# Causal attention: two head slots in the two halves of the partitions, matmuls of both passes in alternation

### Which function is being tuned?

```python
q = (x @ Wq).reshape(b, n, H, HD).transpose(0, 2, 1, 3)   # k and v likewise; H = 16, HD = 8, n = 2048
scores = jnp.einsum('bhqd,bhkd->bhqk', q, k) / np.sqrt(HD)
causal = jnp.tril(jnp.ones((n, n), dtype=bool))
scores = jnp.where(causal, scores, -jnp.inf)
attn = jax.nn.softmax(scores, axis=-1)
ctx = jnp.einsum('bhqk,bhkd->bhqd', attn, v)
ctx = ctx.transpose(0, 2, 1, 3).reshape(b, n, d)
return ctx @ Wo + bo
```

### Which lines change?

Each of the four tiles loses its slot dimension: slot 0 lies in partitions 0 to 63, slot 1 in 64 to 127, and a matmul reads 48 (pass 1) or 51 (pass 2) of them. The mask on a diagonal block is added by two matmuls of 64 rows in place of one of 128. Score blocks and units alternate one by one, the values of round r - 2 stand in the middle of round r, and `probs` has four buffers in place of two. The clearing of the four tiles goes; one constant tile more (`eyes`) is loaded. In the diff, small edits that follow from these are left out.

```diff
-    MROW = 64
+    HALF = P // 2
+    MROW = ROWS
...
+    def rows_of(slot, n, first=0):
+
+        return slice(HALF * slot + first, HALF * slot + first + n)
...
-        qA, kA, qB, kB = (sb(name, [P, 2, S], BF16) for name in ("qA", "kA", "qB", "kB"))
+        qA, kA, qB, kB = (sb(name, [P, S], BF16) for name in ("qA", "kA", "qB", "kB"))
         v = sb("v", [P, NT, P])
         v_head = sb("v_head", [P, 2, NT, 32])
-        ident_b = sb("ident_b", [P, P], BF16)
-        masks = sb("masks", [P, 2, P])
-        masks_b = sb("masks_b", [P, 2, P], BF16)
+        eyes = sb("eyes", [P, 2, P])
+        eyes_b = sb("eyes_b", [P, 2, P], BF16)
+        masks = sb("masks", [P, 2, 2, P])
+        masks_b = sb("masks_b", [P, 2, 2, P], BF16)
...
-                    for z in (qA, kA, qB, kB):
-                        nc.vector.memset(z[:], 0.0).then_inc(zeroed, 1)
+                    for base in (0, HALF):
+                        nc.vector.memset(kB[base + 32:base + HALF, :], 1.0).then_inc(zeroed, 1)
                     nc.vector.memset(v_head[:], 0.0).then_inc(zeroed, 1)
                     nc.vector.memset(block_max[:], -3e38)
                     nc.vector.memset(zero[:], 0.0)
-                    dve.wait_ge(zeroed, 5)
-                    nc.vector.memset(kB[MROW:MROW + 3, :, :], 1.0)
+                    dve.wait_ge(zeroed, 3)
                     nc.vector.memset(v_head[:, :, :, HD:2 * HD], 1.0)
...
-            probs = msb("probs", [P, 2, 4, CW])
+            probs = msb("probs", [P, 4, 4, CW])
...
-                            sp.dma_start(dst[0:ROWS, u, :], src).then_inc(a_loaded[u], 16)
+                            sp.dma_start(dst[rows_of(u, ROWS), :], src).then_inc(a_loaded[u], 16)

                     def copy_b(u):
-                        sp.dma_start(qB[0:ROWS, u, :], qA[0:ROWS, u, :]).then_inc(b_loaded[u], 16)
-                        sp.dma_start(kB[0:ROWS, u, :], kA[0:ROWS, u, :]).then_inc(b_loaded[u], 16)
+                        sp.dma_start(qB[rows_of(u, ROWS), :], qA[rows_of(u, ROWS), :]).then_inc(b_loaded[u], 16)
+                        sp.dma_start(kB[rows_of(u, ROWS), :], kA[rows_of(u, ROWS), :]).then_inc(b_loaded[u], 16)
...
-                        if not (first and u == 0 and r < 2):
-                            act.wait_ge(pv_mm, it * (2 * NR) + (NR * u + r - 1))
-                        nc.scalar.activation(probs[:, r % 2, 2 * s:2 * s + 2, :].rearrange("p a n -> p (a n)"),
+                        if not (first and u == 0 and r < 4):
+                            act.wait_ge(pv_mm, it * (2 * NR) + (NR * u + r - 3))
+                        nc.scalar.activation(probs[:, (NR * u + r) % 4, 2 * s:2 * s + 2, :].rearrange("p a n -> p (a n)"),
                                              psum[:, 2 * s:2 * s + 2, :].rearrange("p a n -> p (a n)"),
                                              ACT.Exp, scale=SCALE).then_inc(exp_done, 1)
...
-                                if r == 0 and (u or not first):
+                                if r == 1 and (u or not first):
...
+                    def hide(out, slot, m):
+                        rows = rows_of(slot, HALF)
+                        nc.tensor.matmul(out, eyes_b[rows, 0, :], masks_b[rows, 0, m, :], start=False, stop=False)
+                        return nc.tensor.matmul(out, eyes_b[rows, 1, :], masks_b[rows, 1, m, :], start=False, stop=True)
+
...
-                        mm = nc.tensor.matmul(psum[:, bank, 0:width], qA[:, slot, qt * P:(qt + 1) * P],
-                                              kA[:, slot, kc * CW:kc * CW + width], start=True, stop=not own)
+                        rows = rows_of(slot, ROWS)
+                        mm = nc.tensor.matmul(psum[:, bank, 0:width], qA[rows, qt * P:(qt + 1) * P],
+                                              kA[rows, kc * CW:kc * CW + width], start=True, stop=not own)
                         if own:
-                            mm = nc.tensor.matmul(psum[:, bank, width - P:width], ident_b[:], masks_b[:, 0, :],
-                                                  start=False, stop=True)
+                            mm = hide(psum[:, bank, width - P:width], slot, 0)
...
-                    def scores(it, u, r, s, first):
-                        if r == 0 and s == 0:
+                    def scores(it, u, r, j, first):
+                        if r == 0 and j == 0:
                             pe.wait_ge(b_loaded[u], it * 48 + 48)
-                        if not (first and u == 0 and r == 0):
-                            pe.wait_ge(exp_done, it * (4 * NR) + (2 * NR * u + 2 * r + s - 1))
-                        for j in (2 * s, 2 * s + 1):
-                            kt, c = ROUNDS[r][j]
-                            own = kt // TPC == c
-                            at = P * (kt % TPC) if own else 0
-                            mm = nc.tensor.matmul(psum[:, j, at:CW], kB[:, u, kt * P:(kt + 1) * P],
-                                                  qB[:, u, c * CW + at:(c + 1) * CW], start=True, stop=not own)
-                            if own:
-                                mm = nc.tensor.matmul(psum[:, j, at:at + P], ident_b[:], masks_b[:, 1, :], start=False, stop=True)
-                        mm.then_inc(scores_mm, 1)
+                        if j % 2 == 0 and not (first and u == 0 and r == 0):
+                            pe.wait_ge(exp_done, it * (4 * NR) + (2 * NR * u + 2 * r + j // 2 - 1))
+                        kt, c = ROUNDS[r][j]
+                        own = kt // TPC == c
+                        at = P * (kt % TPC) if own else 0
+                        rows = rows_of(u, MROW + 3)
+                        mm = nc.tensor.matmul(psum[:, j, at:CW], kB[rows, kt * P:(kt + 1) * P],
+                                              qB[rows, c * CW + at:(c + 1) * CW], start=True, stop=not own)
+                        if own:
+                            mm = hide(psum[:, j, at:at + P], u, 1)
+                        if j % 2:
+                            mm.then_inc(scores_mm, 1)

...
-                                                  probs[:, r % 2, j, at:CW], start=(r == same[0]), stop=(r == same[-1]))
+                                                  probs[:, (NR * u + r) % 4, j, at:CW], start=(r == same[0]), stop=(r == same[-1]))
...
-                                scores(it, u, r, 0, first)
-                                some(1)
-                                scores(it, u, r, 1, first)
-                                some(1)
-                                if r:
-                                    values(it, u, r - 1, first)
+                                for j in range(2):
+                                    scores(it, u, r, j, first)
+                                    some(1)
+                                if r >= 2:
+                                    values(it, u, r - 2, first)
                                 elif u:
-                                    values(it, 0, NR - 1, first)
+                                    values(it, 0, NR - 2 + r, first)
                                 elif not first:
-                                    values(it - 1, 1, NR - 1, False)
+                                    values(it - 1, 1, NR - 2 + r, False)
+                                for j in range(2, 4):
+                                    scores(it, u, r, j, first)
+                                    some(1)
                                 some(9)
                     pairs(pe, body)
-                    values(NH // 2 - 1, 1, NR - 1, False)
+                    for r in (NR - 2, NR - 1):
+                        values(NH // 2 - 1, 1, r, False)
...
-    d["c_masks"] = np.stack([hide, hide.T], axis=1)
+    halves = lambda m: np.tile(m.reshape(2, P // 2, *m.shape[1:]).swapaxes(0, 1), (2,) + (1,) * m.ndim)
+    d["c_masks"] = halves(np.stack([hide, hide.T], axis=1))
+    d["c_eyes"] = halves(np.eye(P, dtype=np.float32))

```

More of the change, by code:

```diff
@@ L1068, in _ @@
                 def _(sp):
-                    for dst, src in ((wqkv, w["wqkv"]), (wo, w["wo"]), (bo, w["bo"]), (masks, w["masks"])):
+                    for dst, src in ((wqkv, w["wqkv"]), (wo, w["wo"]), (bo, w["bo"]), (masks, w["masks"]), (eyes, w["eyes"])):
                         sp.dma_start(dst[:], src).then_inc(w_loaded, 16)
@@ L1077, in _ @@
                         sp.wait_ge(parts_stored[m], 16 * NB * NCH)
-                W_LOADED = 4 * 16
+                W_LOADED = 5 * 16
                 @block.gpsimd
@@ L1083, in _ @@
                     pool.wait_ge(w_loaded, W_LOADED)
-                    nc.gpsimd.tensor_copy(ident_b[:], ident[:])
+                    nc.gpsimd.tensor_copy(eyes_b[:], eyes[:])
                     nc.gpsimd.tensor_copy(masks_b[:], masks[:]).then_inc(consts_b, 1)
@@ L1201, in max_rows_back @@
                         sp.wait_ge(turn_stored, count)
-                        sp.dma_start(qB[MROW:MROW + 3, u, :], turn_d[:, u, :, :].rearrange("j a q -> j (a q)")).then_inc(b_loaded[u], 16)
```

(7 more changed lines are left out.)

### Where does the old version spend its time?

One profiled execution on the slowest core, in us unless ns is written; L12 is line 12 of the kernel. 1 busy time (PEld: TensorE's weight loads), 2 busy tenths in 40 slices (PEclk: granted clock), 3 DMA queues, 4 the chain that ended last, 5 costly groups with the idle time before them and its releaser, 6 DMA issues. The chain is left out here.

```text
span 2877.9 us, 43248 instructions
## 1 busy us (share of the span) xinstructions
PE 2366.5 (82%) x14616; PEld 1473.6 (51%) x14678; DVE 1748.3 (61%) x3412; ACT 1051.4 (37%) x1599; POOL 545.4 (19%) x605
## 2 busy tenths in 40 slices
PE   3799999956999996534879799987999988988758
PEld 1233333324666663213768688874666655664425
DVE  3777777726666677783766667756666662333242
ACT  1166666641222225653343434322222222443331
POOL 3000000000000001082756465230000004001110
PEclk8699999976999997755887788987999997997869
DMA  3111111120000002435232423300000000000000
GB/s 105 32 32 39 28 28 39 25 50 9 19 19 19 19 14 71 133 102 137 74 82 70 107 74 103 78 9 12 18 18 19 19 20 1 0 1 17 3 18 15
DMA packets 198755, 121.06 MB, mean 42 GB/s; under 512 B 100034, under 2 KB 187012, under 8 KB 196340
## 3 DMA queue, kind: packets, MB, share of 16 engines
q1 hardware_dynamic: 198644, 119.56, 16.1%
HBM read 75.02 MB, written 38.21 MB: 39 GB/s over the span
## 5 line engine op out<-in xcount | busy, mean ns | idle before, releaser
L1406 DVE TENSOR_REDUCE l_block_max<-psum 128x1 f32<-128x512 f32 (+3 forms) x640 | 364.2, 607 | 131.4 <-PE psum L1325 77.5
L1292 ACT ACTIVATE l_probs<-psum 128x1024 f32<-128x1024 f32 x320 | 315.2, 1022 | 219.1 <-PE psum L1346 158.2
L410 ACT ACTIVATE l_hidden<-psum 128x512 f32<-128x512 f32 x288 | 172.0, 597 | 608.0 <-PE psum L429 608.0
L439 PEld LDWEIGHTS psum<-l_experts,l_hidden 128*128 128x128 f32 x2304 | 304.3, 193 | 161.8 <-issue 133.6
L517 DVE SCALAR_TENSOR_TENSOR x_sb<-psum,l_weight,x_sb 128x128 f32<-128x128 f32 x1152 | 323.8, 344 | 80.8 <-PE psum L439 80.4
L439 PE MATMUL psum<-l_experts,l_hidden 128*128 128x128 f32 x2304 | 307.4, 277 | 19.6 <-DVE l_hidden L474 19.6
L429 PE MATMUL psum<-l_xnT,l_experts 128*128 128x512 f32 x576 | 301.8, 606 | 4.6 <-DVE l_score L481 4.6
L432 PE MATMUL psum<-l_xnT,l_experts 128*128 128x512 f32 x576 | 298.9, 601 | 0.0
L474 DVE TENSOR_TENSOR l_hidden<-l_hidden,psum 128x512 f32<-128x512 f32 x288 | 197.9, 687 | 144.6 <-PE psum L432 144.4
L1325 PE MATMUL psum<-l_kA,l_qA 128*128 128x512 bf16 (+3 forms) x588 | 198.9, 371 | 51.9 <-DVE l_block_max L1406 28.6
L1325 PEld LDWEIGHTS psum<-l_kA,l_qA 128*128 128x128 bf16 x640 | 55.0, 97 | 265.1 <-DVE l_block_max L1406 234.5
(11 more groups left out here) (291 smaller groups left out, 3630.4 us busy)
## 6 DMA issues: line engine op xcount, KB each, us to landing
l_qkv_d<-l_mixed SPq DMA_DIRECT2D x16, 1024.0 KB, 5.1
l_qkvT<-l_qkv_d SPq DMA_DIRECT2D x16, 1024.0 KB, 4.9
l_GT<-l_alpha_d SPq DMA_DIRECT2D x32, 512.0 KB, 5.4
l_experts<-in_r_experts SPq DMA_DIRECT2D x72, 192.0 KB, 2.4
l_inv_d<-l_inv SPq DMA_DIRECT2D x32, 128.0 KB
l_invT_d<-l_an SPq DMA_DIRECT2D x32, 128.0 KB
l_inv<-l_inv_d SPq DMA_DIRECT2D x64, 64.0 KB, 2.2
l_invT<-l_invT_d SPq DMA_DIRECT2D x64, 64.0 KB, 2.2
```

The costliest lines, as they stand in the source:

```text
L410: nc.scalar.activation(hidden[:, c, :], psum[:, c % 2, :], ACT.Silu).then_inc(silu_done, 1)
L439: last = nc.tensor.matmul(psum[:, 4 + c, t * P:(t + 1) * P], hidden[:, c, t * P:(t + 1) * P], experts[:, u, 2, :], start=True, stop=True)
L1292: nc.scalar.activation(probs[:, r % 2, 2 * s:2 * s + 2, :].rearrange("p a n -> p (a n)"), psum[:, 2 * s:2 * s + 2, :].rearrange("p a n -> ...
L1406: nc.vector.tensor_reduce(block_max[:, slot, qt, kc:kc + 1], psum[:, bank, 0:width], AX.X, ALU.max).then_inc(p1_read, 1)
```

### How fast was the old version?

| what | before |
|---|---|
| time, median of 3 runs | 2886.7 us (2880.88 to 2899.98) |
| profiled execution, its own time | 2879.73 us |
| its span in the trace | 2877.9 us |
| TensorE matmul busy over the span | 2366.5 us (82%) |
| VectorE busy | 1748.3 us (61%) |
| ScalarE busy | 1051.4 us (37%) |
| mean granted TensorE clock (1.00 is full) | 0.873 |

### What happened to the run time?

Change in run time: +1.2%.

The kernel after takes 2924.08 us (median of 4 runs, 2917.07 to 2938.67), the kernel before 2885.86 us beside it: ratio 1.0124, 95% interval 1.0084 to 1.0164. The ratio is an estimate with an interval, not the quotient of the two medians. The change made the kernel slower.

The account below looks back on a forecast made before the run. Pass 2 was taken to be bound by a cycle of TensorE waiting for PSUM banks and VectorE running dry, not one engine's work. The terms -20 + 7 - 9 = -22 us gave 2865 us, range 2815 to 2910.

Parts of the forecast that it names:

- the start: Before attention, VectorE clears four large tiles and one row block until about 26.6 us; two small fills instead save about 9 us.
- the score block between the values and the next maximum block: In pass 2 rounds with both blocks in the same half, it lengthens the cycle by about 0.2 us.
- the second mask: On each diagonal in pass 2, a second mask matmul costs about 0.05 us.
- the net figure of 0.08 us: In pass 2, 86 rounds were estimated to take 0.08 us more each, +7 us.
- the end of the values' wait for the exponentials: In pass 2, values two rounds behind take away their wait for the exponentials, 22 us.
- the overlap of the halves: In pass 2, blocks in opposite halves run side by side, hiding up to 0.21 us; 58 rounds with 0.35 us less, -20 us.
- the clock of 1.00: From 122 to 605 us TensorE was read as busy for 448 us at a granted clock of 1.00.
- the way to the other side: In pass 2 the halves don't overlap at all: 144 rounds each 0.25 us longer, +36 - 9, time 2914 us.

### Why was the prediction wrong?

The prediction was 2865 us, somewhat faster; the kernel took 2924.08 us against 2885.86, ratio 1.0124 (1.0084 to 1.0164).

**The main cause is the alternating order, at two places.** With the new order alone, on tiles of 128 rows, the kernel took 2907.24 us against 2880.11, ratio 1.0084; with the halves alone, in the old order, it took 2885.69 us against the same 2880.11, ratio 0.9996. Keeping halves and late values but going back to the old order gave 1.0031 (0.999 to 1.0071). At full clock a head takes 31.3 us before and 32.3 after. Two blocks of matmuls matter here: score blocks, which ScalarE takes up, and maximum blocks, which VectorE empties. Swapping the two that follow the values took the head from 32.3 to 31.1 us. On top of that, with order and halves together TensorE stayed at half clock over the first 52 us of pass 2; with the order alone it did so for 2 us, with the halves in the old order for 16. For the clock the order is not enough by itself: with a filler matmul ahead of pass 2, the same order and halves got full clock after 15 us.

**The budget of attention, from the two traces.** The start came 8.0 us earlier (first score block at 114.0 in place of 122.0 us). From there to the third head's maxima it took 69.1 us in place of 51.2: +17.9, nearly all of it the clock, since the new order alone took 51.1 and the halves alone, at half clock for 16 us, 54.6. The next 13 heads at 32.3 in place of 31.3 us are +13; three of them met short dips of the clock, +4.7 (a second trace of the same kernel had one such head). From the last maxima to the last score block it is 29.5 in place of 26.3: +3.2. The sum, -8.0 + 17.9 + 13 + 4.7 + 3.2, is about +31 us, and the last score block came at 635.4 in place of 604.8. The code behind attention is the same; in eight traces it took 2273 to 2307 us, whichever kernel ran, so the rest of what the whole kernel lost is not put down to the change. The prediction had about -22 us for the same sum.

**Right: the start.** The prediction gave 9 us for two small fills in place of the clearing of four tiles; the trace shows 8.

**Right in kind, wrong in size: the score block between the values and the next maximum block.** VectorE empties two PSUM banks while TensorE adds up the values, and what comes first behind the values decides when VectorE goes on. The prediction put the score block there at about 0.2 us per round where both blocks lie in the same half. Swapping just these two gave 31.1 us per head in place of 32.3: 0.20 us in each of the six rounds without overlap, nothing in the four with it. That swap is the run that shows the steady part of the cause. After the change a head took 1.0 us more although its four rounds with overlap took 0.4 less, so the other six took 1.4 more: 0.23 each, close to the 0.2 for this block plus the 0.05 that the prediction gave for the second mask. The failing step was the net figure of 0.08 us for these rounds, on 86 rounds +7 us where 0.23 makes about +20. The terms come near 0.08 only with a credit for the end of the values' wait for the exponentials (22 us over 144 rounds, 0.15 each). In the old order, values two rounds behind took 31.5 us per head and values one round behind 31.4: the credit was nothing. The values' wait for ScalarE fell from 10.1 to 7.4 us over 300 us, and their wait put down to issue rose from 14.8 to 18.2.

**Wrong in size: the overlap of the halves.** The prediction gave 0.35 us less in each of the four rounds per head in which the two blocks lie in opposite halves. The matmuls do run side by side: two of 512 columns started at 428.01 and 428.02 us. The Trainium skill, page "TensorEngine Tiling (Array Packing)", section "Key Properties", says that tiles run matmuls in parallel; this trace agrees. But four such rounds took 12.18 us after the change and 418.03 - 405.43 = 12.60 before: 0.1 us per round, on 58 rounds about -6 us in place of -20. TensorE came to the next bank sooner and then waited for VectorE there, 0.30 us at 429.19. The same page of the Trainium skill, section "PSUM Bottleneck", says that tiling speeds up TensorE and not the emptying of PSUM; here four rounds gained 0.4 us where 1.4 had been counted.

**Missing: the clock.** The prediction took the clock of 1.00, read over pass 2 of the kernel before, for granted in the kernel after. But in that trace the stretch ahead of pass 2, from 78 to 122 us, stood at 0.50, and how soon TensorE would leave it was a condition of the forecast that went unsaid. It is worth about 18 us: when a filler matmul behind each maximum block ahead of pass 2 moved its start to 142 us, the same order and halves got full clock 15 us into pass 2, and pass 2 took 503.4 in place of 521.4 us. (The filler itself put off pass 2 by 28 us, and the kernel gained nothing: 2927.27 us.)

**Near in number, wrong in kind: the way to the other side.** The prediction's slow case, 2914 us, supposed that the halves don't overlap at all. The time came within 10 us of it by chance: the halves do overlap, and the loss came from the order and the clock.

**Open.** What holds the clock down wasn't settled. It isn't lack of busy time in the records (10.00 of 10 us busy at 0.50), it isn't the width of the matmuls alone and not the order alone, and it came in three traces of three that have both parts and no filler. The traces show what TensorE did meanwhile. In the kernel after, the two blocks ran side by side up to 129 us, then one behind the other up to 161, where both lie in the same half, and side by side again from 162 (timeline of TensorE in the kernel after):

```profile
127.87 0.63 PE L1356 MATMUL psum<-l_qB,l_kB 51*128 51x512 bf16 x1
127.87 0.63 PE L1336 MATMUL psum<-l_kA,l_qA 48*128 48x512 bf16 x1
...
139.25 0.63 PE L1336 MATMUL psum<-l_kA,l_qA 48*128 48x512 bf16 x1
139.68 0.63 PE L1356 MATMUL psum<-l_qB,l_kB 51*128 51x512 bf16 x1
```

The clock rose at about 167 us, in these later rounds; the 32 us of blocks one behind the other all went at 0.50. In the three traces with halves and a short stretch (old order, old order with late values, filler) it rose within 2 us of the end of the first side-by-side rounds, 15 to 16 us into pass 2. So in the long stretch the rise did not come in the first head's side-by-side rounds, which lasted some 15 us there too, but in the next head's. Why it failed to come in the first was not tested.

### What carries over to other kernels?

When an engine issues in a fixed order and another empties its banks, put first behind a long block that fills none of those banks (here the values) the work that the other engine is waiting for: one swap of two lines was worth 1.2 us of 32.3 per head. Count the gain of matmuls that run side by side by the whole cycle with the engine that empties PSUM, and not by the columns hidden: here it was 0.1 us per round in place of 0.35, because TensorE then waited for VectorE. Read the granted clock at the start of a stage as a condition of the forecast: if the stage before it ran at half clock, a change to the stage's matmuls may move the point at which it rises.

### What did the hardware show beyond that?

TensorE stayed at a granted clock of 0.50 from 130 to 160 us with 10.00 of every 10 us busy. A matmul of 128 rows and 512 columns behind each maximum block, mostly of zeros, also left the clock at 0.50, with 10.00 of 10 us busy from 130 to 140. The Trainium skill, page "TensorE: Matmul & The Clock Gate", section "What's actually happening", says that the throttled state is the default and that activity releases it. If activity is read as busy time in the records, the clock would have risen early in both; busy time in the records did not release it in these runs, and the measurement decides.

Two matmuls of 51 and 48 rows and 512 columns in opposite halves cost the time of one: they started at 428.01 and 428.02 us and the next pair at 428.24, 0.23 us later. In the same half, one such matmul at 421.31 us was followed by the next at 421.53.
